# Rows with bias and normed outputs prepared by GpSimd in the self-attention; the second bias added by VectorE

**Trace summary.** One profiled execution on the slowest core, in us unless ns is written; L12 is line 12 of the kernel. 1 busy time (PEld: TensorE's weight loads), 2 busy tenths in 40 slices (PEclk: granted clock), 3 DMA queues, 4 the chain that ended last, 5 costly groups with the idle time before them and its releaser, 6 DMA issues. The chain is left out here.

```text
span 1680.4 us, 29040 instructions
## 1 busy us (share of the span) xinstructions
PE 1451.7 (86%) x9973; PEld 750.6 (45%) x9974; DVE 1189.7 (71%) x1725; ACT 843.4 (50%) x1709; POOL 741.6 (44%) x465
## 2 busy tenths in 40 slices
PE   5996999999999999999548889863499999999996
PEld 3551222222222222222323445432388887888885
DVE  4758999999999999994366776425666565655653
ACT  2332888888888888888214445430032222222221
POOL 1005999999910000000131321110258876888784
PEclk8996999999999999999767878665599999999998
DMA  3577455564513112000455656445623322233231
GB/s 120 189 219 214 144 152 139 162 196 144 160 49 95 32 32 84 2 1 1 143 103 121 152 122 124 96 104 203 261 41 54 61 53 46 53 57 54 54 57 17
DMA packets 134790, 172.68 MB, mean 103 GB/s; under 512 B 30008, under 2 KB 100089, under 8 KB 134187
## 3 DMA queue, kind: packets, MB, share of 16 engines
q1 hardware_dynamic: 107499, 119.26, 26.6%
q0 software_dynamic: 27200, 52.24, 12.8%
HBM read 102.09 MB, written 66.25 MB: 100 GB/s over the span
## 5 line engine op out<-in xcount | busy, mean ns | idle before, releaser
L1118 DVE TENSOR_REDUCE sa_half_maxs<-sa_psm 128x2 f32<-128x1024 f32 x512 | 604.4, 1221 | 32.1 <-PE sa_psm L983 23.5
L1102 ACT ACTIVATE sa_p<-sa_pss 128x512 f32<-128x512 f32 x1024 | 532.9, 604 | 90.5 <-PE sa_pss L1026 90.3
L1026 PE MATMUL sa_pss<-sa_q,sa_k 49*128 49x512 f16 x1024 | 312.2, 385 | 7.7
L1041 PE MATMUL sa_pso<-sa_p,sa_v 128*32 128x512 f32 x2048 | 274.4, 608 | 18.8 <-ACT sa_o L1079 9.4
L2320 ACT ACTIVATE moe_h<-moe_psh,moe_b 128x256 f32<-128x256 f32 x312 | 122.2, 474 | 332.4 <-PE moe_psh L2257 332.4
L983 PE MATMUL sa_psm<-sa_k,sa_q 48*128 48x512 f16 x1024 | 259.7, 393 | 13.1 <-DVE sa_half_maxs L1118 12.8
L1026 PEld LDWEIGHTS sa_pss<-sa_q,sa_k 49*128 49x128 f16 x1024 | 77.7, 94 | 320.5 <-ACT sa_p L1102 265.2
L2255 PE MATMUL moe_psh<-moe_hh,w_high 128*128 128x256 f16 x624 | 172.8, 277 | 0.0
L1391 POOL TENSOR_TENSOR x_xb<-x_xb,early_bo 128x1024 f32<-128x1024 f32 x4 | 9.5, 2378 | 370.0 <-DMA x_xb<-in_x 370.0
L2256 PE MATMUL moe_psh<-moe_hl,w_high 128*128 128x256 f16 x624 | 172.8, 277 | 0.0
L2257 PE MATMUL moe_psh<-moe_hh,w_low 128*128 128x256 f16 x624 | 172.6, 277 | 0.0
(11 more groups left out here) (205 smaller groups left out, 2047.8 us busy)
## 6 DMA issues: line engine op xcount, KB each, us to landing
sa_w_stage<-in_w POOLq DMA_DIRECT2D x32, 512.0 KB, 5.4
dram_sa_v<-qkv_v_sb SPq DMA_DIRECT2D x8, 1024.0 KB, 5.3
dram_sa_qk_parts<-qkv_part SPq DMA_DIRECT2D x16, 512.0 KB, 6.7
sa_v<-dram_sa_v SPq DMA_DIRECT2D x16, 512.0 KB, 5.8
dram_w_high<-sa_w_high POOLq DMA_DIRECT2D x32, 256.0 KB, 2.7
dram_w_low<-sa_w_low POOLq DMA_DIRECT2D x32, 256.0 KB, 3.1
dram_sa_raw<-sa_o SPq DMA_DIRECT2D x4, 2048.0 KB, 8.8
w_high<-dram_w_high SPq DMA_DIRECT2D x16, 512.0 KB, 15.2
```

The lines of the kernel that those rows point to most:

```text
L1026: pe.matmul(ps_s[place % SBANKS][:], k_st[u][rows, j0 + j, kt * kp:(kt + 1) * kp], q_st[u][rows, j0 + j, half * HALF:(half + 1) * HALF], s ...
L1041: mm = pe.matmul(ps_o[h * VW:(h + 1) * VW, :], v_st[u][:, kt, v_at:v_at + VW], probs[n % PSLOTS][h][:], start=(kt == 0), stop=(kt == key_t ...
L1102: act.activation(probs[n % PSLOTS][h][:], ps_s[place % SBANKS][:], ACT.Exp, scale=float(DH) ** -0.5).then_inc(read, 1)
L1118: dv.tensor_reduce(half_maxs[U % 2][:, at % 2, :, c], ps_m[z][:], AX_X, ALU.max).then_inc(taken, 1)
```

**Old kernel.**

| | us |
|---|---|
| median of 3 runs | 1674.48 (1670.7 to 1675.24) |
| the profiled execution, its own time | 1682.22 |
| its span, first to last instruction | 1680.4 |
| mean granted TensorE clock in it | 0.905 of full speed |
| PE / DVE / ACT / POOL busy | 1451.7 / 1189.7 / 843.4 / 741.6 |

**Task.**

```python
q = _ln(latents, sa_ln_g, sa_ln_b)
x = latents + _mha(q, q, sa_in_w, sa_in_b, sa_out_w, sa_out_b)        # self-attention, 16 heads of 16
qc = _ln(x, ca_q_ln_g, ca_q_ln_b)
kv = _ln(tokens, ca_kv_ln_g, ca_kv_ln_b)
x = x + _mha(qc, kv, ca_in_w, ca_in_b, ca_out_w, ca_out_b)            # cross-attention, 77 keys
return _fuse_moe(x, moe_ln_g, moe_ln_b, router_w, ...)                # 8 experts, the best 2 of each row
```

**Modification.**

1. **In the self-attention, on POOL**, after block 0 is prepared: for blocks 1 to 7 POOL issues a load of the block's x, adds the first bias and issues a store to a new DRAM buffer `xb_dram`. Then for blocks 1 to 5 (batch entries 0 to 2) it issues eight loads (raw outputs and reciprocals), multiplies and stores to `on_dram`. It waits for each batch entry's raw outputs and reciprocals. Two of the stage buffers of the weight cutting are used for this.
2. **DVE** makes the reciprocals of batch entries 1 and 2 during the self-attention as well, and SP stores them there; in the cross phase only those of entry 3 are left.
3. **Cross phase**: SP loads the rows with bias instead of x (one load of the same size), and for blocks 1 to 5 one load of the normed output in place of eight. PE waits for that load itself. POOL has no `biased_x` and no `biased_x1` any more, and `normed_o1` for blocks 6 and 7 alone.
4. `biased_x1(t)` goes to **DVE**, into step t (not t+2), between `invert(t-3)` and `cut_low(t, 0)`.

```diff
@@ attention_program
-    first_recip = 2 * (batch_groups + 1) * fills + lead
+    recip_at = [2 * (batch_groups * (b + 1) + 1) * fills + lead for b in range(BATCH - 1)]
...
+            for b in range(BATCH - 1):
+                if U == 2 * batch_groups * (b + 1) + 3:
+                    sp.wait_ge(recip_ready, b + 1)
+                    sp.dma_start(r1[b].rearrange("(p n) -> p n", p=P), early["recips1"][:, b, :]
+                                 ).then_inc(recip_stored, 16)
...
+        W = TPB * P
+        for t in range(1, blocks):
+            rows = w_stage[t % 2]
+            if t >= 3:
+                pool.wait_ge(biased_out, 16 * (t - 2))
+            pool.dma_start(rows[:].rearrange("p (j d) -> p j d", d=D),
+                           a["x"].rearrange("(b j p) d -> b p j d", p=P, j=TPB)[t]).then_inc(biased_in, 16)
+            pool.wait_ge(biased_in, 16 * t)
+            pool.tensor_tensor(rows[:].rearrange("p (j d) -> p j d", d=D), rows[:].rearrange("p (j d) -> p j d", d=D),
+                               early["bo1"][:, None, :].broadcast_to([P, TPB, D]), ALU.add).then_inc(biased, 1)
+            pool.wait_ge(biased, t)
+            pool.dma_start(xb_dram[t], rows[:]).then_inc(biased_out, 16)
+        pool.wait_ge(biased_out, 16 * (blocks - 1))
+        for t in range(1, NORMED):
+            b, half = divmod(t, SEQ // W)
+            cols = slice(half * W, (half + 1) * W)
+            raw, recip = w_stage[0], w_stage[1]
+            pool.wait_ge(stored[b % 2], STORES * (b // 2 + 1))
+            pool.wait_ge(recip_stored, 16 * (b + 1))
+            pool.wait_ge(normed_out, 16 * (t - 1))
+            for h in range(HG):
...
+            pool.wait_ge(normed_in, 16 * 2 * HG * t)
+            pool.tensor_tensor(raw[:], raw[:], recip[:], ALU.mult).then_inc(normed, 1)
+            pool.wait_ge(normed, t)
+            pool.dma_start(on_dram[t], raw[:]).then_inc(normed_out, 16)
+        pool.wait_ge(normed_out, 16 * (NORMED - 1))
...
@@ cross_phase, SP
+                def load_on1(t):
+                    sp.dma_start(o1T[t % 2][:].rearrange("p c n -> p (c n)"), on_dram[t]).then_inc(o1_loaded[t % 2], 16)
...
                     sp.wait_ge(y1_done, 2 * (t + 1))
-                    load_o1(t + 2)
-                    load_r1(t + 2)
+                    if t + 2 < NORMED:
+                        load_on1(t + 2)
+                    else:
+                        sp.wait_ge(r1_stored, 16)
+                        load_o1(t + 2)
+                        load_r1(t + 2)
...
@@ cross_phase, POOL
                 for t in range(STEPS):
-                    biased_x(t)
                     normed_o1(t)
-                    biased_x1(t - 2)
                     normed_o2(t - 4)
...
@@ cross_phase, DVE
                         if t > 0:
-                            dv.wait_ge(xb1_ready, t)
+                            dv.wait_ge(x_loaded[u], 16 * (uses(t, 2) - (u == 0)))
...
+                def biased_x1(t):
+                    if not here(t):
+                        return
+                    dv.wait_ge(x1_ready, 2 * (t + 1))
+                    if t >= LATE:
+                        dv.wait_ge(x2_ready, 2 * (t - LATE + 1))
+                    dv.tensor_tensor(xb2[t % LATE][:], x1[t % 2][:], bo2[:, None, :].broadcast_to([P, TPB, D]),
+                                     ALU.add).then_inc(xb2_ready, 1)
...
-                        dv.reciprocal(recips1[:, 1:BATCH - 1, :], sums1[:, 1:BATCH - 1, :]).then_inc(recips1_ready, 1)
...
                     invert(t - 3)
+                    biased_x1(t)
                     cut_low(t, 0)
```

More of the change, by code:

```diff
@@ L781, in attention_program @@
     EARLY = 16 * (13 + 2 * len(K_STACK) + 2)
-    first_recip = 2 * (batch_groups + 1) * fills + lead
+    recip_at = [2 * (batch_groups * (b + 1) + 1) * fills + lead for b in range(BATCH - 1)]
+    biased_in, biased, biased_out = (sem(n) for n in ("biased_in", "biased", "biased_out"))
+    normed_in, normed, normed_out = (sem(n) for n in ("normed_in", "normed", "normed_out"))
+    blocks = N // (TPB * P)
+    NORMED = blocks - SEQ // (TPB * P)
     LOADS = 16 * 2 * 2 * len(Q_STACK)
@@ L1134, in _, with cross_phase @@
                 take(n)
[L1135 to L1140, removed]
+            for b in range(BATCH - 1):
+                if n == recip_at[b]:
+                    dv.wait_ge(sums_loaded[b], 16)
+                    dv.reciprocal(early["recips1"][:, b, :], early["sums1"][:, b, :]).then_inc(recip_ready, 1)
+def cross_phase(nc, a, early, xb_dram, on_dram, raw1, r1, q_dram, r2, x2_dram, xhat_dram, logits):
     T = N // (TPB * P)
@@ L1202, in cross_phase @@
         x_loaded, o1_loaded = sems(2, "x_loaded"), sems(2, "o1_loaded")
[L1203 to L1204 removed]
+        on1_ready, xb2_ready, on2_ready = (sem(n) for n in ("on1_ready", "xb2_ready", "on2_ready"))
         y1_done, y2_done, x1_ready, x2_ready = (sem(n) for n in ("y1_done", "y2_done", "x1_ready", "x2_ready"))
@@ L1230, in uses, with o1_loads @@
             return t // depth + 1
+        def o1_loads(t):
+            whole = len([s for s in range(1, min(t + 1, NORMED)) if s % 2 == t % 2])
+            return 16 * (whole + (2 * HG if t >= NORMED else 0))
         def rows_of(ap, t):
@@ L1379, in normed_o1 @@
                 def normed_o1(t):
-                    if not here(t) or t == 0:
+                    if not here(t) or t < NORMED:
                         return
                     u = t % 2
-                    pool.wait_ge(o1_loaded[u], O_LOADS * (uses(t, 2) - (u == 0)))
+                    pool.wait_ge(o1_loaded[u], o1_loads(t))
                     pool.tensor_tensor(o1T[u][:], o1T[u][:], r1T[u][:], ALU.mult).then_inc(on1_ready, 1)
-                def biased_x(t):
-                    if not here(t) or t == 0:
-                        return
-                    u = t % 2
-                    pool.wait_ge(x_loaded[u], 16 * (uses(t, 2) - (u == 0)))
-                    pool.tensor_tensor(xb1[u][:], xb1[u][:], bo1[:, None, :].broadcast_to([P, TPB, D]), ALU.add
-                                       ).then_inc(xb1_ready, 1)
-                def biased_x1(t):
-                    if not here(t):
-                        return
-                    pool.wait_ge(x1_ready, 2 * (t + 1))
-                    if t >= LATE:
-                        pool.wait_ge(x2_ready, 2 * (t - LATE + 1))
-                    pool.tensor_tensor(xb2[t % LATE][:], x1[t % 2][:], bo2[:, None, :].broadcast_to([P, TPB, D]),
-                                       ALU.add).then_inc(xb2_ready, 1)
                 def normed_o2(t):
@@ L2387, in build @@
     r1 = scratch("sa_recips", (BATCH, HEADS * SEQ), F32)
+    xb1 = scratch("sa_xb", (blocks, P, TPB * D), F32)
+    on1 = scratch("sa_on", (blocks, P, DC * TPB * P), F32)
     r2 = scratch("ca_recips", (blocks, HEADS * TPB * P), F32)
```

40 lines of the change are left out of this document (22 added, 18 removed).

**Estimate beforehand.** Busy times named no bound; DVE standing until POOL's instruction ends was taken to be on the path. 30.4 - 1.5 - 0.1 - 0.7 - 0.5 = 27.6 us, from the median 1674.5 to 1647; range 1635 to 1662.

**After the run.** The edit saved 1.3% of the run time.

The changed kernel takes **1654.92 us** (median of 4 runs, 1653.10 to 1658.05) against 1674.86 for the kernel before on the same chip (4 runs): ratio 0.9866, 95% interval 0.9832 to 0.9900. A later repeat gave 1654.37 against 1677.86, ratio 0.9859 [0.9835, 0.9882]. So the gain is 20 to 23.5 us by the medians. Of these 28.1, 4.0 lie in the route and expert phases, which the change does not touch; 24.1 lie in the two phases that it touches.

What follows compares the result with a forecast made beforehand.

Steps and rivals of the forecast that it cites:

- rival A: Cross phase: the stall goes, but PE's clock and SP's list keep steps 4 to 6 long; 1657 us, chance 0.20.
- B: Cross phase: DVE's new biased_x1 meets POOL's remaining instructions, and 18.8 us come back; 1666 us, chance 0.05.
- steps 4 to 6: Cross phase: without POOL's triple each step falls to 28.5 us, gaining 3.8, 6.0 and 6.0 us.
- C: Self-attention: POOL's list ends late and delays the front phase; 1740 us at 10 us a load, chance 0.03.
- D: Cross phase: DMA traffic makes DVE's long instructions, so only the 2.8 us cost remains; 1677 us, chance 0.04.
- step 0: First step of the cross phase: removed reciprocals lie in front of a wait for ACT, so 0 us.
- steps 1, 2, 3: Cross phase: DVE's stalls beside POOL's triple come off, 6.2, 4.2 and 4.2 us; sum 14.6, bounds 10.4 and 20.6.
- costs in these steps: Cross phase: 1.5 us for biased_x1 on DVE and 0.5 us for POOL's remaining normed_o1 of blocks 6 and 7.
- front phase: Self-attention: 0.1 us for two more DVE reciprocals and 0.7 us for joins caught by POOL, the latter bounded by 0 and 5.

Runs made afterwards that it cites:

- e4: The changed kernel with idle POOL additions, results unread, put back at the old places of the cross phase: 1680.32 us against 1677.66 for the kernel before.
- e1: The changed kernel's self-attention, its prepared blocks unused, in front of the cross phase of the kernel before: 1677.23 us against 1677.66 for the kernel before.
- e10: The changed kernel itself, run again with nothing altered: 1654.37 us against 1677.86 for the kernel before.
- e7: The changed kernel with SP's refill of o1 moved behind the loads of q: 1655.55 us against 1680.44 for the kernel before.
- e8: The changed kernel with biased_x1 moved on DVE from before cut_low to behind route: 1654.79 us against 1680.44 for the kernel before.
- e3: The kernel before with only biased_x1 moved from POOL to DVE: 1666.86 us against 1677.66 for the kernel before.
- e6: The changed kernel with POOL's twelve new self-attention instructions each waiting for a DVE join: 1653.08 us against 1680.44 for the kernel before.

**Why the prediction was right, and where a term was off.**

The forecast was faster, 1647 us, 1635 to 1662; measured 1654.92, inside the range and 8 us above the number. The mechanism held: long DVE rows had a POOL partner, they went with it (the changed kernel), they came back with it alone (e4), and one and the same step is short where POOL's instructions miss `normalise1` (e1). Neither rival A nor B came about as a whole: in steps 4 to 6 A has some truth (below), and no `biased_x1` was caught. C: POOL's last issue ended at 746.6 us (750 forecast), and the loads were in time; its sign, a first out-projection later than 815 us, was there all the same (816.24), by the joins. D is refuted by e4. Of the other signs, the self-attention was to end at most 2 us later (3.5 in the stage), and steps 4 to 6 were to take 27.8 to 29 us at a clock above 0.9, which step 6 alone did. (The block that step 7 has no more to prepare is block 8, not 9; the blocks are 0 to 7.)

By the terms of the sum, on the profiled pair:

```
term                                    forecast          measured
step 0                                       0              3.2
steps 1, 2, 3                      6.2, 4.2, 4.2     4.2, 5.8, 2.3
steps 4, 5, 6                      3.8, 6.0, 6.0     1.8, 4.9, 5.6
  costs in these steps (1.5 + 0.5)        -2.0      in the above
front phase (0.1 + 0.7)                   -0.8             -4.0
steps 7 to 11                                0              0.2
sum                                       27.6             24.1
```

- **Step 0** was left out, by a row that I had passed over: DVE's L1702 in step 0 of before takes 2.07 us beside POOL's `normed_o1(1)`, which starts at 821.23. It accounts for 2 of the 3.2 us; the rest is open (the changed kernel's own step 0 took 20.41 in e10 and 19.33 here). That step 0's 3.2 us make up for the 3.2 that the front phase cost beyond its forecast is luck.

```profile
821.51 2.07 DVE L1702 TENSOR_TENSOR x_r0sq<-x_r 128x4 f32<-128x4 f32 x1 [0.51 <-ACT x_r L1595]
```

- **Steps 1 to 3** gave 12.3 for 14.6, within the bounds of 10.4 to 20.6. In step 1 DVE released 6.2 us and PE's wait for xhat1 fell from 11.49 to 5.27 us, but PE then waits 2.23 us for q at 848.66, where it had none: the stall had hidden a load, and what this chain of latencies gave back was its stall less the next latency. In step 2 a third instruction was caught, for 0.84 us at 867.77, and the gain was 5.8. In step 3 PE is busy for 24.45 of 26.24 us at a clock of 0.74: it became the bound, as the lower end had it. e4, with the stall back and a clock of 0.80, takes 26.07 there, so that step's gain isn't shown to come from the meetings.
- **Steps 4 to 6** gave 12.3 with the costs in them, 13.8 forecast. The clock rose to 0.94 in steps 5 and 6, but in step 4 only to 0.89: the first eight matmuls of out2 took 3.78 us there, where the same eight take 1.99 in step 7, at the higher level of 2.4 GHz. This and the waits for q (1.73 and 1.63 us) are rival A in part. Why the clock was low there I did not settle. Moving SP's refill (e7) gained nothing, since the next DMA on SP's list then comes last; so what is left between 29.3 and step 7's 27.7 us may be spread over several latencies on SP's list; that is a guess. It is also not there in every execution: the changed kernel again (e10) takes 31.25 us for step 5, at a clock of 0.89 and with 2.37 us of waiting for q, and 27.70 for step 6. And the rows from which I worked were those of an execution that was caught at `normalise1` in all three steps; e1's, with the same cross phase, was not, and took 6.1 us less for steps 0 to 6.
- **`biased_x1`**: 1.17 us each as forecast (1.2); in step 4 PE waits 1.06 us for `cut_low` behind it. With e8's 0.7 us a cost of about 1 to 2 us is likely, not shown (in e3 the wait at this place was 1.72 us).
- **The front phase** is the term that failed in size: 0.7 us forecast for the joins; in the profiled execution the stage is 3.5 us longer and the start 4.0 later, in e10's 1.3 and 0.5. I had counted 1.4 hits of at most 1.0 us, half of them swallowed. But POOL makes an addition every 8.2 to 13.3 us and DVE a join every 20, so hits aren't independent draws; a hit costs up to 2 us and not 1, since the row of 1.15 in the earlier trace rows was a hit of the tail of an instruction; and the first 1.5 us or so of excess cost nothing (the table above), once and not for each hit. My bounds (0 to 5) held it.
- The last 4 us of the profiled pair's difference lie in phases that nothing has changed, and the profiled execution of before was 7.4 us above its median. On the medians' scale the change is worth 20 to 23.5 us and not the 27.6 that I subtracted. Of the 8 us by which the forecast missed, 3.5 are its terms (27.6 for 24.1); the other 4.5 are that I subtracted what a slow execution showed from the median of faster ones.

**What to carry to other kernels.**

When a DVE instruction on a handful of numbers takes as long as a POOL instruction, look for the row on POOL that ends with it, and don't count POOL's idle time as room: ask when DVE issues its next TENSOR_TENSOR or TENSOR_SCALAR from SBUF. Read the same step in a second execution before you price it: here it took 34.57 us in one and 29.40 in another. Work moved to POOL goes where DVE reads PSUM, and if the stage is tight it is held by a semaphore until DVE's exposed instruction is done: POOL waited up to 16 us an instruction in e6 and nobody waited for POOL, though the medians show no gain from it. A stall taken away can give back less than its length (step 1: 4.2 of 6.2 us); look for a load that the stall had hidden.

**What the runs showed of the hardware that was not expected.**

- A memset on POOL, which only writes SBUF, holds up DVE's TENSOR_SCALAR of 128 x 4 for up to 2.37 us, and lets TENSOR_TENSOR with both inputs in SBUF pass in 0.16 us. So a writing POOL instruction in place of a reading one takes away only about a third of the cost here (some 18 us for 27, each to some 6 us).
- Four numbers a partition are enough for a TENSOR_SCALAR to be caught; its free time is 0.17 us.
- A stall on DVE can cost more than its length where PE's clock is lower with it. With e4's instructions back, three DVE instructions of step 5 take 5.4 us more than free and the step takes 6.1 us more; step 5's clock is 0.76 and PE's busy time 32.32 us, for 0.94 and 26.13 in the changed kernel, for the same 187 instructions. Why the clock differs from step to step was not tested.
